# A four-stage image network: from stages over all four images to a pipeline over the images, with another LSTM input projection

## The chip, the cores and the metric

The kernel runs on one core of a Trainium2 chip. The metric is device time in microseconds (us). The core's engines are TensorE (PE in the profile; PEld is its weight load), VectorE (DVE), ScalarE (ACT), GpSimd (POOL) and SyncE (SP), which here only issues DMAs. The engines run their own instruction streams and meet at semaphores.

## The reference

The input x is float32, 4 images × 32 channels × 96 × 96. Four layers follow one another, each of the form `x = x + layer(gn(x))`, where `gn` normalises each channel of each image over its 96 × 96 pixels:

1. Halo attention: blocks of 8 × 8 queries, each against a 14 × 14 window of keys, 4 heads of 8 channels, with a learned bias on the keys; 144 blocks an image.
2. An LSTM with 128 hidden units that runs along the 96 columns, one sequence for each of an image's 96 rows, with a linear layer from 128 back to 32 channels:

```
x_gates = einsum('ntc,gc->ntg', y, W_ih) + b_ih + b_hh
g = xg + h @ W_hh.T          # four gates of 128
c = sigmoid(f) * c + sigmoid(i) * tanh(gg);  h = sigmoid(o) * tanh(c)
out = h @ W_lin.T + b_lin
```

3. A deformable 3 × 3 convolution: a 3 × 3 convolution gives 18 offsets and 9 masks per pixel; each of the 9 taps samples the normalised image at its offset position with bilinear weights (four neighbours), and a 3 × 3 product of 32 × 32 weights follows.
4. A product of each 8 × 8 block with a constant 8 × 8 matrix from the left and from the right.

## The kernel before

Four functions run one behind another, each over all four images at once. The image x stays on chip in float32 for the whole program, as (4 images × 32 channels) partitions × rows × columns, so each image fills 32 of the 128 partitions.

`halo_attention_layer`: groups of six blocks, four images to a step. TensorE projects q, k and v in float32 (`project`: L579 is the q projection, six products of 64 columns, written x12 in the timeline, as a float32 product appears as two matmuls with a load each). The parts of q and k are written as several bfloat16 terms to two DRAM tensors and read back as stacks, by SP's DMAs. Then TensorE computes scores (L597), VectorE takes the row maxima (L473), TensorE turns the scores (L612), ScalarE takes exponentials (L391; one for each pair of turned scores), and TensorE multiplies by v (L627, `sums`). POOL copies windows, splits q and k into bfloat16 terms (L291) and adds the attention to x.

`lstm_layer`: the partition is (image, channel), and a sequence's input must lie on its own partitions beside all other terms, so the normalised image is split into three bfloat16 terms and copied, in five chunks (`CHUNKS`), by 16 SP DMAs a chunk from SBUF to SBUF (L772) into `xs`, where 4 × 32 partitions hold the terms of one image. Two chains of two images each run through 96 steps. Per step, chain and gate there are two bfloat16 products of 192 columns (L927, L928: the input) and a float32 one (L931: the recurrence), all into one PSUM bank; ScalarE takes the gate function with the bias (L838) and the tanh of the cell (L843); VectorE makes the cell (L872 to L876) and the hidden state (L881); the linear layer (L936) and its addition follow a step behind (L888).

`deformable_layer`: ScalarE and TensorE turn the normalised image, row by row, into a DRAM table (`sample_table`) of which one row holds a pixel and its three neighbours (turning L1321, stores on SP L1118); TensorE makes the offsets (L1333), ScalarE adds their bias (L1186), and VectorE turns them (L1245) and makes indices and weights (to L1265). Then come 288 units of 32 pixels by 4 images: nine indirect gathers on POOL (L1145), one for each tap, and on VectorE the weighting (L1279), two adds (L1281, L1283) and a transpose (L1287), into a ring of eight slots; TensorE convolves (L1342) behind every 12 units, and VectorE adds to x.

`block_transform_layer`: row groups are normalised on ScalarE, turned on TensorE (L1496), multiplied by a 128 × 128 matrix (L1505), added and stored.

Every engine's instructions are in program order, written out by hand; there is no planner.

Of the kernel before, what the change touches and what calls it, by code (L numbers as in the profile page):

```python
# [4 lines left out]
F32 = mybir.dt.float32  # L5
BF16 = mybir.dt.bfloat16
# [6 lines left out]
P = 128  # L13
B, C, H, W = 4, 32, 96, 96
HALO = 3
XROWS = HALO + H + 21
GN_EPS = 1e-5
XPARTS = 3
STATS = 24


def instance_stats(eng, x_rows, stats, mean_var, sem, loaded):


    flat = x_rows.rearrange("p h w -> p (h w)")
    n = H * W // 512
    for i in range(n):
        if i % (n // len(loaded)) == 0:
            eng.wait_ge(loaded[i // (n // len(loaded))], 16)
        eng.bn_stats(stats[:, 6 * i:6 * i + 6], flat[:, 512 * i:512 * (i + 1)]).then_inc(sem, 1)  # L30
    eng.wait_ge(sem, n)
    eng.bn_aggr(mean_var, stats[:, 0:6 * n]).then_inc(sem, 1)
    return n + 1


def known_stats(eng, pieces, mean_var, sem):

    eng.bn_aggr(mean_var, pieces[:, :]).then_inc(sem, 1)  # L38
    return 1


def is_first(i):

    return isinstance(i, int) and i == 0


def wait_apart(eng, sem, value, passed):


    eng.wait_ge(sem, value)  # L50
    eng.sem_inc(passed, 1)

# [9 lines left out]
NHB = H // BLOCK  # L62
# [3 lines left out]
NFILL = 6  # L66
MISC = 13


def halo_attention_layer(nc, x_in, x, w_q, w_k, w_v, rel, head_mask, head_rows, identity, k_parts, q_parts,  # L70
                         stats_out):

    ctx = ExitStack()  # L80
    with ctx:
        def sb(name, shape, dt=F32):
            return ctx.enter_context(nc.sbuf_tensor("l0_" + name, shape, dt))

        def sem(name):
            return ctx.enter_context(nc.semaphore("l0_" + name))

        stats = sb("stats", [P, 6 * (H * W // 512)])
        mv = sb("mv", [P, 2])
        std = sb("std", [P, 1])  # L90
        rstd = sb("rstd", [P, 1])
        shift = sb("shift", [P, 1])
        eps = sb("eps", [P, 1])
# [3 lines left out]
        relb = sb("relb", [P, WIN, WIN])  # L97
        hmask = sb("hmask", [P, 2])
        ident = sb("ident", [P, P])
        strip = sb("strip", [P, 2, WIN, SCOLS])  # L100
        xwin = sb("xwin", [P, 2, NB, KEYS])
        k32 = sb("k32", [P, NB, KEYS])
# [13 lines left out]
        def ps(name):  # L116
            return ctx.enter_context(nc.psum_tensor("l0_" + name, [P, 512], F32))
# [1479 lines left out]
```

## Time and profile before

| what | us |
|---|---|
| three runs | 5329.79, 5336.64, 5344.88 (median 5336.64) |
| profiled execution | 5332.1 |
| its span | 5330.1 |
| PE busy | 1727.4 (32%) |
| DVE busy | 1975.6 (37%) |
| ACT busy | 937.3 (18%) |
| POOL busy | 3145.1 (59%) |

The span goes from the first to the last instruction of the profiled execution; its own time has what lies around the span too. An engine's share is its busy time over the span, over all stages. The granted clock (PEclk) is the part of TensorE's full speed that the chip grants: 1.00 is 2.4 GHz and 0.50 is 1.2 GHz; its mean over the span is 0.648.

### The profile page before, as it was taken

The numbers are of one execution on the slowest core, as the hardware profiler recorded it, in microseconds if no ns is written. First come the engines' busy times: TensorE is split into PE (matmuls) and PEld (weight loads), VectorE is DVE, ScalarE is ACT, GpSimd is POOL, SyncE is SP. The second block draws the span as 40 slices with busy tenths as digits, with TensorE's granted clock in tenths as the row PEclk, the third lists the DMA queues.
The fourth block names the chain that finished last, engine by engine and source line by source line (L and its number), as shares of the span: only waits on it lengthen the run. The fifth ranks groups of instructions, "written<-read, shape, count | busy, mean of one in ns | idle before, by whom it ended". The sixth has DMA issues, their size and how long they took to land.

```text
span 5330.1 us, 57786 instructions
## 1 busy us (share of the span) xinstructions
PE 1727.4 (32%) x20016; PEld 1285.6 (24%) x20016; DVE 1975.6 (37%) x3460; ACT 937.3 (18%) x1742; POOL 3145.1 (59%) x3034
## 2 busy tenths in 40 slices
PE   5888888489984010100101010010101010010002
PEld 4767767367762000000000000000000000000002
DVE  4555655666653323232232323232232323223222
ACT  3555555267762000000000000000000000000001
POOL 4333333710003777777777777777777777777773
PEclk9888888799986555555555555555555555555556
DMA  5555555410023111111111111111111111111111
GB/s 171 160 163 167 163 164 155 116 30 0 0 75 114 51 49 47 46 47 47 47 47 47 47 47 47 47 47 48 46 47 47 47 47 47 47 47 47 47 47 62
DMA packets 183774, 369.09 MB, mean 69 GB/s; under 512 B 56888, under 2 KB 81464, under 8 KB 183176
## 3 DMA queue, kind: packets, MB, share of 16 engines
q1 hardware_dynamic: 100616, 196.03, 12.8%
q0 software_dynamic: 82944, 170.04, 11.8%
q8 instruction: 156, 2.56, 0.2%
q14 instruction: 58, 0.48, 0.0%
HBM read 252.59 MB, written 103.23 MB: 67 GB/s over the span
## 4 chain that ended last, share of the span: by engine, by line
issue 69%; DMA 1%; PE 1%; DVE 0%; ACT 0%; SPq 0%; DVEq 0%; ACTq 0%; PEldq 0%
DMA sample_table<-l_tab 1%; PE l_o L1505 0%; PE l_t L1496 0%; DVE l_tab L1224 0%; PE l_tab L1321 0%; DMA l_ident<-identity 0%; SPq L1118 0%; ACT l_strip L1168 0%; ACT L1153 0%; DVE x L1219 0%; SPq L1412 0%; ACT l_tab L1173 0%; ACT l_xr L1432 0%; PE l_out L1321 0%; DVE l_mv L38 0%
## 5 line engine op out<-in xcount | busy, mean ns | idle before, releaser
L1145 POOL DMA_INDIRECT l_got<-sample_table,l_index x2592 | 2675.6, 1032 | 1032.3 <-issue 923.5
L1279 DVE TENSOR_TENSOR l_got<-l_got,l_weight 128x1152 f32<-128x1152 f32 x288 | 395.2, 1372 | 2425.6 <-DMA l_got<-sample_table,l_index 2424.9
L1342 PE MATMUL l_out<-l_turned,l_wout 128*128 128x384 f32 x432 | 200.1, 633 | 3090.8 <-issue 1567.8
L1342 PEld LDWEIGHTS l_out<-l_turned,l_wout 128*128 128x128 f32 x432 | 107.2, 255 | 3200.8 <-issue 1629.2
L1186 ACT ACTIVATE l_ot<-l_off,l_obias 128x768 f32<-128x768 f32 x12 | 10.8, 900 | 3018.1 <-remote 2989.2
L473 DVE TENSOR_REDUCE l_mx<-l_s 128x2 f32<-128x392 f32 x590 | 303.7, 556 | 313.4 <-PE l_s L597 301.6
L931 PE MATMUL l_g<-l_hid,l_whh 128*128 128x192 f32 x1536 | 406.6, 347 | 0.0
L391 ACT ACTIVATE l_pt<-l_st 98x1024 f32<-98x1024 f32 x288 | 292.9, 1021 | 327.9 <-PE l_st L612 327.4
L1127 POOL MEMSET l_cw<- 128x1152 f32 x1 | 1.1, 1062 | 469.6 <-POOLq L693 469.6
L838 ACT ACTIVATE l_gate<-l_g,l_bias 128x192 f32<-128x192 f32 x768 | 271.0, 418 | 40.0 <-PE l_g L931 39.9
L291 POOL CAST l_kp<-l_k 128x1176 bf16<-128x1176 f32 x26 | 30.3, 1167 | 373.6 <-DVE l_k L456 373.6
L931 PEld LDWEIGHTS l_g<-l_hid,l_whh 128*128 128x128 f32 x1536 | 238.5, 196 | 0.3
L1333 PE MATMUL l_off<-l_near,l_cw 128*128 128x384 f32 x432 | 180.2, 544 | 175.0 <-issue 167.8
L627 PE MATMUL l_pv<-l_pt,l_v 98*16 98x64 f32 x9216 | 208.8, 236 | 66.5 <-issue 61.1
L1281 DVE TENSOR_TENSOR l_red<-l_got 128x576 f32<-128x576 f32 x288 | 218.2, 758 | 9.9
L927 PE MATMUL l_g<-l_xs,l_wa 128*128 (+1 forms) x768 | 194.3, 253 | 28.8 <-SPq L765 28.8
L612 PE MATMUL l_st<-l_qst,l_kst 98*98 98x128 bf16 x2312 | 201.0, 237 | 2.4 <-DMA l_qst<-l_mparts 2.4
L597 PE MATMUL l_s<-l_kst,l_qst 96*128 96x196 bf16 x1180 | 173.9, 276 | 65.5 <-issue 55.5
L928 PE MATMUL l_g<-l_xs,l_wb 128*128 (+1 forms) x768 | 192.2, 250 | 0.0
L612 PEld LDWEIGHTS l_st<-l_qst,l_kst 98*98 98x98 bf16 x2312 | 183.1, 140 | 4.3 <-DMA l_qst<-l_mparts 3.1
L627 PEld LDWEIGHTS l_pv<-l_pt,l_v 98*16 98x16 f32 x9216 | 154.6, 104 | 108.2 <-issue 83.4
L1333 PEld LDWEIGHTS l_off<-l_near,l_cw 128*128 128x128 f32 x432 | 89.2, 207 | 247.0 <-issue 202.5
(148 smaller groups left out, 2982.2 us busy)
## 6 DMA issues: line engine op xcount, KB each, us to landing
l_kst<-k_parts SPq DMA_DIRECT2D x51, 882.0 KB, 6.3
l_got<-sample_table,l_index POOLq DMA_INDIRECT x2592
l_qst<-q_parts SPq DMA_DIRECT2D x51, 576.0 KB, 9.0
k_parts<-l_kp SPq DMA_DIRECT2D x26, 882.0 KB, 4.5
sample_table<-l_tab SPq DMA_DIRECT2D x52, 392.0 KB
k_parts<-l_kp SPq DMA_DIRECT2D x26, 588.0 KB, 4.0
q_parts<-l_qp SPq DMA_DIRECT2D x26, 576.0 KB, 4.7
q_parts<-l_qp SPq DMA_DIRECT2D x26, 384.0 KB, 3.8
```

The costliest lines, as they stand in the source:

```text
L391: act.activation(pt[:, slot].rearrange("p k a c n -> p (k a c n)"), st_ps[slot][0:HKEYS, :], ACT.Exp).then_inc(exp_done, 1)
L473: dve.tensor_reduce(mx[:, par, j // 3, 2 * (j % 3):2 * (j % 3) + 2], s_ps[j % 2][:, 0:2 * KEYS].rearrange("p (k n) -> p k n", n=KEYS), AX. ...
L612: mm = pe.matmul(st_ps[slot][0:HKEYS, at:at + P], kst[0:ROWS + 2, half, b // 2, b % 2, pair, blk, HKEYS * chunk:HKEYS * (chunk + 1)], qst[ ...
L627: mm = pe.matmul(pv_ps[32 * h:32 * h + 2 * D, QS * blk:QS * (blk + 1)], v[:, half, 2 * blk + chunk, b, h, :], pt[:, slot, k, h // 2, chunk ...
L838: act.activation(gate[:, c, g, :], gate_ps(c, g), FUNC[g], bias=bias[:, SLICE[g]:SLICE[g] + 1]).then_inc(gates_act[c], 1)
L927: pe.matmul(gate_ps(c, g), wa[:, w], xin, start=True, stop=False)
L931: pe.matmul(gate_ps(c, g), whh[:, w], hid[:, c, s % 2], start=False, stop=True).then_inc(gates_done[c], 1)
L1145: pool.indirect_dma_start(out=got[:, slot, n, :], out_offset=None, in_=table, in_offset=bass.IndirectOffsetOnAxis(ap=at, axis=0)).then_inc ...
L1279: dve.tensor_tensor(corners, corners, w, ALU.mult).then_inc(weighted, 1)
L1281: dve.tensor_tensor(red[:, par], got[:, slot, :, 0:2 * C], got[:, slot, :, 2 * C:4 * C], ALU.add).then_inc(reduced, 1)
L1333: mm = pe.matmul(off_ps[:, 512 * half:512 * half + N], cw[:, tap, :], near[:, top:top + GROUP, dx:dx + W], start=(tap == 0), stop=(tap == ...
L1342: mm = pe.matmul(out_ps[k % 2][:, 0:N], wout[:, n, :], turned[:, k % 2, n, :], start=(n == 0), stop=(n == NTAP - 1))
```

## The change

Nearly the whole file is rewritten. The four functions become one `network`, in which the partition is (part j of 24 rows, channel) of one image: an image fills all 128 partitions, and x holds two images at a time. Each engine runs phases q = 0 to 4. In phase q the block transform of image q − 2 comes first, then attention, LSTM and preparation (sample table, offsets, indices) of image q. At fixed points of phase q, VectorE, and TensorE two points later, does the units and convolutions of image q − 1; a table `DUE` says how many of the 72 units an image has are due by which point:

```
STAGES = (("l3", 4, 4), ("pre", 6, 7), ("l0", 3 * NU, 31), ("l1", W, 60), ("prep", 8, 64))
```

(name, number of points, units due by its end: four points of the transform, six ahead of the attention loop, 72 in it, 96 in the LSTM, one a step, eight in the preparation; the rest follow behind it.) POOL does nothing but some constants at the start and the gathers, six slots ahead at most. What POOL did in attention is on ScalarE (window copies, bfloat16 casts) and VectorE (splits, additions). The load of image q stands on SP behind the store of image q − 2. Statistics come per part, and a small product with a constant matrix takes the mean over an image's four parts (`combine`).

In the LSTM an image's 96 sequences are one chain of 96 columns. The input no longer passes through bfloat16 terms and copies: VectorE writes the normalised image to `xn`, and for each gate and each part j a float32 product of 24 columns takes it from there, with weights of 128 × 128 that are zero outside part j's 32 partitions. The bias enters by a bfloat16 product with rows of ones. The four sums stand in two PSUM banks a step; the tanh gate is one activation, the three sigmoids are one of 288 columns.

The gathers, the four operations of a unit, and the kinds of products in attention and transform stay.

In the diff, the lines taken out are the old copies (SP) and products (TensorE) of `lstm_layer`; of those put in, `inputs`, `recurrence` and the loop over t are TensorE's, `point` is VectorE's, the loop with the gathers POOL's, and the loop over q VectorE's, with TensorE's alike.

```diff
...
-                for b in range(B):
-                    for row, piece in enumerate((0, 1, 2, 0)):
-                        sp.dma_start(xs[32 * row:32 * row + 32, b, first:last, :],
-                                     part[32 * b:32 * b + 32, k % 2, piece, 0:last - first, :]).then_inc(stacked[k], 16)
...
-                    pe.matmul(gate_ps(c, g), wa[:, w], xin, start=True, stop=False)
-                    pe.matmul(gate_ps(c, g), wb[:, w], xin, start=False, stop=False)
-                    pe.matmul(gate_ps(c, g), whh[:, w], hid[:, c, s % 2], start=False, stop=True).then_inc(gates_done[c], 1)
...
+                def inputs(t):
+                    tt = W * p + t
...
+                    wait(pe, g_act, tt - 1)
+                    wait(pe, ifo_act, tt - 1)
+                    for n, g in enumerate((2, 0, 1, 3)):
+                        w = slice(HID * g, HID * (g + 1))
+                        dst = g_ps[t % 2][:, 0:W] if n == 0 else ifo_ps[t % 2][:, W * (n - 1):W * n]
+                        pe.matmul(dst, bw[0:96, w], ones[0:96, :], start=(n < 2), stop=False, skip_group_check=True)
+                        for j in range(J):
+                            mm = pe.matmul(dst[:, R * j:R * (j + 1)], wih[:, j, w], xn[:, t, :], start=False, stop=(t == 0), skip_group_check=True)
...
+                def recurrence(t):
+                    tt = W * p + t
+                    pe.wait_ge(hid_done, tt)
+                    for n, g in enumerate((2, 0, 1, 3)):
...
+                        mm = pe.matmul(dst, whh[:, w], hist[:, (t - 1) % HIST, :], start=False, stop=True, skip_group_check=True)
...
+                inputs(0)
+                for t in range(W):
+                    if t > 0:
+                        recurrence(t)
+                    if t + 1 < W:
+                        inputs(t + 1)
+                    if t % LIN == 0 and t > 0:
+                        linear(t // LIN - 1)
+                    point(p)
...
+            def point(q):
+                i = point_count[q]
+                point_count[q] += 1
+                while units_done[q] < DUE[q][i]:
+                    unit(q - 1, units_done[q])
+                    units_done[q] += 1
+                while i >= LAG_ADD and GUNITS * (groups_added[q] + 1) <= DUE[q][i - LAG_ADD]:
+                    add_group(q - 1, groups_added[q])
+                    groups_added[q] += 1
...
+            for p in range(B):
+                pool.wait_ge(tab_stored, 16 * len(TSTORES) * (p + 1))
+                for u in range(UNITS):
+                    uu = UNITS * p + u
+                    if u % CH == 0:
+                        pool.wait_ge(index_ready, NCH * p + u // CH + 1)
+                    wait(pool, reduced, uu - RING + 1)
...
+                    for n in range(NTAP):
+                        at = index[:, u // CH, u % CH, n:n + 1].bitcast(U32)
+                        pool.indirect_dma_start(
+                            out=got[:, uu % RING, n, :], out_offset=None, in_=tables[p],
+                            in_offset=bass.IndirectOffsetOnAxis(ap=at, axis=0)).then_inc(gathered[uu % RING], 16)
...
+            for q in range(B + 1):
+                if q >= 2:
+                    transform(q - 2)
+                elif q < 2:
+                    for i in range(4):
+                        point(q)
+                if q < B:
+                    attention(q)
+                    lstm(q)
+                    prepare(q)
+                while point_count[q] < len(DUE[q]):
+                    point(q)
+                if q < B:
+                    pixel_math(q, 2)
+            transform(B - 1)
```

## Rows read from the trace of the kernel before

**Rows 1.** The page's slices: POOL's busy tenths in 40 equal parts of the span.

```profile
POOL 4333333710003777777777777777777777777773
```

**Rows 2.** By stage: stretch, length, busy (x instructions) of PE, PEld, DVE, ACT, POOL, PEclk, DMA share, GB/s.

```profile
88.00:978.00 890.00, 735.48 (x14617) 624.46 (x14615) 510.42 (x1030) 454.47 (x536) 320.28 (x360) 0.86 0.59 165
978.00:1110.00 132.00, 54.27 (x324) 41.31 (x325) 93.77 (x72) 32.27 (x85) 94.95 (x34) 0.67 0.37 83
1110.00:1554.00 444.00, 435.40 (x3518) 335.18 (x3517) 267.10 (x751) 324.75 (x892) 0.00 (x0) 1.00 0.00 0
1554.00:1664.70 110.70, 78.96 (x313) 44.56 (x314) 51.64 (x128) 60.37 (x138) 3.98 (x5) 0.74 0.61 196
1664.70:5293.00 3628.30, 356.71 (x813) 184.22 (x811) 1002.41 (x1398) 24.95 (x32) 2675.56 (x2592) 0.54 0.17 47
5293.00:5330.10 37.10, 27.52 (x222) 27.18 (x222) 13.98 (x29) 23.92 (x39) 0.10 (x1) 0.85 0.34 135
```

**Rows 3.** Line 1145, gathers: shortest/median/longest ns, first to last start.

```profile
L1145 POOL DMA_INDIRECT l_got<-sample_table,l_index x2592: 940/949/2134, 1664.7 to 5265.6; - x200
```

**Rows 4.** Waits: who waited at which line, for what: total us, times, longest.

```profile
POOL l_got L1145 <- issue: 923.5, 2582, 1.3
```

**Rows 5.** Groups by line, a unit on DVE: busy us, mean ns | idle before.

```profile
L1279 DVE TENSOR_TENSOR l_got<-l_got,l_weight 128x1152 f32<-128x1152 f32 x288 | 395.2, 1372 | 2425.6 <-DMA l_got<-sample_table,l_index 2424.9 <-DVE l_weight L1265 0.4
L1281 DVE TENSOR_TENSOR l_red<-l_got 128x576 f32<-128x576 f32 x288 | 218.2, 758 | 9.9
L1287 DVE STREAM_TRANSPOSE l_turned<-l_samp 128x288 f32<-128x288 f32 x288 | 137.7, 478 | 10.2 <-DVE l_samp L1283 0.2
L1283 DVE TENSOR_TENSOR l_samp<-l_red 128x288 f32<-128x288 f32 x288 | 131.8, 458 | 10.6 <-DVE l_red L1281 0.6
```

**Rows 6.** Line 391, exponentials, columns as in Rows 3.

```profile
L391 ACT ACTIVATE l_pt<-l_st x288: 1003/1023/1026, 79.1 to 966.9; 98x1024 f32<-98x1024 f32 x144
```

**Rows 7.** Timeline of PE: start us, length us, line, operation, count in a run.

```profile
228.29 1.06 PE L612 MATMUL l_st<-l_qst,l_kst 98*98 98x128 bf16 x8
229.15 2.77 PE L579 MATMUL l_misc<-l_strip,l_wq 128*128 128x64 f32 x12
...
564.10 1.51 PE L579 MATMUL l_misc<-l_strip,l_wq 128*128 128x64 f32 x12
...
5320.45 1.50 PE L1505 MATMUL l_o<-l_kron,l_xt 128*128 128x128 f32 x12
```

**Rows 8.** Line 579, the q projections' matmuls, columns as in Rows 3.

```profile
L579 PE MATMUL l_misc<-l_strip,l_wq x312: 272/413/473, 36.1 to 937.4; 128*128 128x64 f32 x156
```

**Rows 9.** Short stretches with TensorE's granted clock, columns as in Rows 2.

```profile
228.50:235.00 6.50, 6.50 (x89) 6.01 (x91) 1.79 (x4) 2.52 (x4) 0.00 (x0) 0.50 0.96 213
564.10:565.50 1.40, 1.40 (x15) 1.37 (x13) 1.12 (x3) 1.02 (x1) 0.08 (x1) 1.00 0.29 93
897.40:904.00 6.60, 6.60 (x72) 6.08 (x74) 2.08 (x4) 2.07 (x3) 0.00 (x0) 0.50 0.77 178
1003.00:1006.50 3.50, 3.50 (x15) 2.96 (x16) 0.00 (x0) 1.25 (x1) 3.35 (x3) 0.50 0.00 0
1006.60:1012.00 5.40, 2.41 (x18) 1.86 (x17) 4.58 (x3) 1.30 (x4) 5.26 (x3) 1.00 0.00 0
```

**Rows 10.** Timeline of PE where the LSTM begins, columns as in Rows 7.

```profile
1003.24 0.90 PE L931 MATMUL l_g<-l_hid,l_whh 128*128 128x192 f32 x2
1003.93 0.37 PE L927 MATMUL l_g<-l_xs,l_wa 128*128 128x192 bf16 x1
```

**Rows 11.** Groups by line, the LSTM on ACT and DVE, columns as in Rows 5.

```profile
L838 ACT ACTIVATE l_gate<-l_g,l_bias 128x192 f32<-128x192 f32 x768 | 271.0, 418 | 40.0 <-PE l_g L931 39.9
L881 DVE TENSOR_TENSOR l_hid<-l_gate,l_tcell 128x192 f32<-128x192 f32 x192 | 105.6, 550 | 89.9 <-ACT l_tcell L843 89.9
```

**Rows 12.** Timeline of PE and DVE behind the table, columns as in Rows 7.

```profile
1638.80 14.85 PE L1333 MATMUL l_off<-l_near,l_cw 128*128 128x384 f32 x36 [3.21 <-ACT l_near L1179]
1654.68 0.98 DVE L1245 STREAM_TRANSPOSE l_raw<-l_ot 128x768 f32<-128x768 f32 x1 [16.92 <-ACT l_ot L1186]
```

More of the change, by code:

```diff
@@ L14 @@
 B, C, H, W = 4, 32, 96, 96
+J = 4
+R = H // J
 HALO = 3
-XROWS = HALO + H + 21
+XR = R + 2 * HALO
 GN_EPS = 1e-5
[L18 to L51, printed above, removed]
 BLOCK = 8
@@ new lines, with due_units @@
+MISC = misc_order()
+NM = len(MISC)
+MISC_NUMBER = {use: n for n, use in enumerate(MISC)}
+STAGES = (("l3", 4, 4), ("pre", 6, 7), ("l0", 3 * NU, 31), ("l1", W, 60), ("prep", 8, 64))
+def due_units(phase):
+    if phase == 0:
+        return [0] * sum(n for _, n, _ in STAGES)
+    due, done = [], 0
+    for name, n, upto in STAGES:
+        if phase < B or name == "l3":
+            due += [done + (upto - done) * (i + 1) // n for i in range(n)]
+            done = upto
+    return due + list(range(done + 1, UNITS + 1)) + [UNITS] * 6
@@ L1136, in _ @@
[L1136 to L1147 removed]
+            n = 0
@@ L1298, in _ @@
[L1298 to L1307 removed]
+                dve.wait_ge(index_ready, n + 1)
+                dve.sem_inc(chain, (n + 1) * MATH - k)
@@ new lines, in convolve, with point @@
+            def convolve(p, k):
+                n = NGRP * p + k
+                pe.wait_ge(samp_turned, GUNITS * (n + 1))
+                wait(pe, rows_added, n - 1)
+                for tap in range(NTAP):
+                    mm = pe.matmul(out_ps[k % 2], wout[:, tap, :], turned[:, k % 2, tap, :], start=(tap == 0), stop=(tap == NTAP - 1))
+                mm.then_inc(convolved, 1)
+            def point(q):
+                i = point_count[q]
+                point_count[q] += 1
+                while i >= LAG_CONV and GUNITS * (groups_done[q] + 1) <= DUE[q][i - LAG_CONV]:
+                    convolve(q - 1, groups_done[q])
+                    groups_done[q] += 1
@@ new lines, in _ @@
+            pe.wait_ge(consts_in, 16 * 7)
+            pe.wait_ge(later_in, 16 * 8)
+            pe.wait_ge(pv_zero, 1)
+            for q in range(B + 1):
+                if q >= 2:
+                    transform(q - 2)
+                else:
+                    for i in range(4):
+                        point(q)
+                if q < B:
+                    attention(q)
+                    lstm(q)
+                    prepare(q)
+                while point_count[q] < len(DUE[q]):
+                    point(q)
@@ L1533 @@
+            transform(B - 1)
 def kernel(**inputs):
```

2293 lines of the change are left out of this document (1085 added, 1208 removed).

## The prediction

> **What bounds the kernel now.** I read the slices of the page first, then the busy time by stage. Four stages stand one behind another: attention to 978 us, the LSTM to 1554, the sample table to 1664.7, the gathers to 5293, the block transform to the end [rows 1, 2]. In the gather stage, 3628 of 5330 us, POOL is busy 2676 us and every other engine little; the reader sees it in the POOL digits, and that nearly all of them are alike. Two more views say what holds POOL: its gathers start from 1664.7 to 5265.6 us, 2592 of them, so one each 1.390 us and nine (a unit) each 12.5 us [rows 3]; and in the list of waits POOL waited for "issue" (2582 times, at most 1.3 us), while DVE waited 2425 us for the gathers [rows 4, 5]. So 288 units × 12.5 = 3600 us of POOL are a floor that the change doesn't move, and the other 1700 us are work that uses POOL little. The LSTM is the one stage where TensorE is busy nearly all the time (435 of 444 us) [rows 2].
>
> **The change part by part.** Images are no longer worked four at a time through each stage. Each runs alone (partition = part of 24 rows, channel) through attention, LSTM and table, and its 72 units run under the next image's stages. So there are five phases: phase 0 without gathers, phases 1 to 3 with the units of the image before, phase 4 with the last 72 units and two transforms.
>
> *Gathers and units.* Same count, same index form: 12.5 us a unit on POOL. On DVE a unit is 1.372 + 0.758 + 0.458 + 0.478 = 3.07 us [rows 5], about 3.3 with gaps, issued at fixed points: 7 units up to the start of the attention loop, 24 in it, 29 in the LSTM, 4 in the table stage, 8 behind it. POOL can run six units ahead.
>
> *Attention.* 288 exponentials start from 79.1 to 966.9 us [rows 6]: 3.09 us per step of two blocks, 72 steps an image. POOL's copies, splits and adds (320 us in this stage) go to ACT and DVE; DVE's 510 us become at most 830, 1.8 to 2.9 us a step [rows 2]. I take 2.4, under TensorE's 3.1, so phase 0 pays 72 × 3.3 = 238 us. In phases 1 to 3 every third step has a unit on DVE; 2.4 + 3.3 = 5.7 us is late for TensorE, whose two score banks DVE frees. By these rows 280, by POOL's pace 24 × 12.5 = 300; I take 308, and 280 to 345 as bounds, the upper one if TensorE's clock falls in the stalls. Start to loop: 79 us before; now about 85 (larger constants, but no way through POOL). In phase 1 POOL's seven units set it, 75; in phases 2 and 3 a transform (37 us for all four images, [rows 2]), the store of its rows and the load of x, queued on SP behind that store, come on top, 95. End of loop and the combination of statistics over the four parts: 10.
>
> *LSTM.* Before, one step serves all four images with two chains; now 96 steps per image, 384 in all, one chain of 96 columns. Per step TensorE issues 4 bfloat16 bias products, 16 float32 products of 128x128 weights with 24 columns, 4 float32 recurrence products of 96 columns, and every fourth step the linear layer. Before, 96 steps from 1003 to 1554 us served all four images at 5.7 us each [rows 2, 10]. What a short float32 product costs is the core. It is two loads and two matmuls. Six products of 64 columns (x12) take 1.51 us at 564 us, the first matmul's own length off (0.272, the shortest of its line, [rows 8]): 1.24/11 = 0.113 a pair; twelve with 128 columns at 5320 take 1.50, the same 0.112 [rows 7]. So 64 and 128 columns cost the same: the load of 128 float32 columns sets the pair, and 24 columns save nothing: 0.226 us a product. The same six at 229 us take 2.77: (2.77 − 0.41)/11 = 0.214 a pair, 0.43 a product [rows 7, 8]. The difference is the clock: 1.00 at 564, 0.50 at 229 [rows 9].
>
> Which of the two levels, 2.4 or 1.2 GHz, will the LSTM have? Before, it has 2.4 throughout [rows 2]; it began at 1.2 with products of 192 columns, a float32 one 0.69 us (1003.24 to 1003.93, [rows 10]), and had 2.4 from 1006.6 on [rows 9]. But from 228.5 to 235 us TensorE was busy for the whole 6.5 us with weight loads nearly throughout (6.01), a good part of them these 64-column products, and stayed at 1.2; six more such stretches are alike, the last from 897.4 to 904 [rows 9]. Being busy with loads and short products didn't raise it there, and products of 192 columns did at 1003. The new LSTM's products are shorter still, 24 columns behind each load, and it begins after a pause for the statistics. I take 1.2 GHz for it.
>
> The Trainium skill, "TensorE: Matmul & The Clock Gate" (Why this matters for your kernels), has it that a TensorE kept busy without idle gaps gets 2.4 GHz. By that rule this LSTM, never idle, would run at the full level, the first rival below; the stretches of [rows 9] at 1.2 speak against it.
>
> At 1.2 GHz a step is 16 × 0.43 = 6.85, recurrence 4 × 0.43 = 1.71 (load-bound too), bias at most 4 × 0.13 (eight bfloat16 products in 1.06 us, [rows 7]) = 0.5, linear 0.2 (four products each fourth step: 4 × 0.43/4 at most, and they stand side by side): 9.25 us. The chain from the last recurrence product to the new hidden state (three activations of at most 0.42, three DVE operations of at most 0.55 us, [rows 11], 2.9 in all) lies beneath the 7.35 us of the next step's input and bias products, and a unit fits in what DVE has left of a step, 6.3 us. The new wait for a landed unit stands on DVE ahead of the next step's three operations; POOL is ahead there, so it is met. At 2.4 GHz that cover is thin: 2.0 us are left to a unit's 3.3, which could cost 29 × 1.3 = 38 us an image. In phases 1 to 3 the convolutions (9 float32 products of 192 columns, 9 × 0.69 = 6.2 us by [rows 10], five per LSTM) add 0.3 a step, less some 17 us for the moments at 2.4 that such long products buy. Phase 0: 96 × 9.25 + 12 = 900; later 96 × 9.55 + 12 − 17 = 912. What goes: the split and the sixteen copies per chunk of the normalised image to partition groups, with the stretch 978 to 1110 in which TensorE was busy only 54 of 132 us [rows 2], about 80 us once.
>
> *Table, offsets.* Table turning and stores took 84 of the 110.7 us (1554 to 1638.8, [rows 2, 12]) for four images, 21 each; first offsets 14.9 us, and index math 9 (from 1655.7, where its turned offsets end, to the first gather at 1664.7) [rows 2, 3, 12]. Per image: statistics 5, turning 20, offsets 15, ot 1, two maths 18, and 3 of the second offsets: 62, with four units 75. The third offsets and math follow at the phase's end: 21 in phase 0, where no units cover the offsets, 10 later.
>
> *Rest of the units.* With the LSTM so long, POOL stands six units ahead at its end, waiting for DVE. Four more follow in the table stage; the last two make 26 us of waiting.
>
> **Sum**, against the profiled execution's 5332.1 us (5330.1 of span and 2.0 around it; the median of the runs, 5336.6, is 0.1% above). Phase 0: 85 + 238 + 10 + 900 + 62 + 21 = 1316. Phase 1: 75 + 308 + 10 + 912 + 75 + 26 + 10 = 1416. Phases 2 and 3: 1436 each. Phase 4: 72 × 12.5 + 30 (last group, statistics, transform, store) = 931. Together 1316 + 1416 + 2872 + 931 + 2 = **6537, say 6540 us**, 23% slower.
>
> **Rivals.**
> 1. *The clock stays at 2.4 GHz in the LSTM* (the other side: faster). Step: 16 × 0.226 + 4 × 0.226 + 0.26 + 0.1 = 4.9, with convolutions 5.0. Phase 0 loses 420 us, phases 1 to 3 417 each: 6540 − 1671 = **4870 us**, or some 110 more where units are late. For it: TensorE never idles there, and the old LSTM held 2.4. Against: [rows 9]. It decides where 1208/1671 = 72% of the LSTM's steps run at 2.4; from there the kernel is faster.
> 2. *Loads cost less behind 24 columns.* Nearest row of a cheaper pair: the bfloat16 ones, at 1.06/8 = 0.13 at 1.2 GHz [rows 7], 0.24 a product as a mean guess: 3.0 us a step less, 384 × 3.0 = 1150, **5390 us**, still not faster. Against: 64 and 128 columns cost the same.
> 3. *All lies under the gathers*: phase 0 at 2.4 GHz, 896, plus 288 × 12.5 plus 30: **4530 us**. It needs a step of 29 × 12.5/96 = 3.8 us; sixteen products alone are 3.6 at the full clock, recurrence 0.9. Against it nearly everything.
> A slower gather beside attention's transfers (the DMA engines are 59% busy there, 17% under the gathers, [rows 2]) would lengthen a phase by little, as POOL waits later; it is in the range.
>
> **How the numbers follow.** Forecast 0.84, rival 1 0.11, rival 2 0.03, rival 3 0.02. The forecast's own bounds: attention ±110 over three phases, the step ±0.3 us × 384 = ±115, table stages and starts ±60, the last 72 units ±40: 6200 to 6900. That leaves out rivals 1 to 3 and 0.05 of the forecast, so the range is 6200 to 6900. About 0.3% is what a measurement of this kernel tells from no change: faster 0.13, same 0.01, slower 0.86.
>
> **What would show it.** Granted clock 0.50 in the long stretches between attention and table; float32 pairs 0.21 us apart there (0.11 would be rival 1, clearly less rival 2); steps of 9 to 9.6 us; POOL idle in the LSTM until DVE frees a slot, and gap-free only in phase 4; TensorE nearly always busy in the LSTM. Gathers far from 1.39 us, or attention loops over 345 us, would break the sum elsewhere. The forecast is wrong if the LSTM runs mostly at 2.4 GHz.

## The result: 32% slower, and the profile after

The changed kernel takes 7043.99 us (median of 8 runs, 7029.28 to 7049.72), the kernel before 5338.83 us beside it; the ratio is 1.3189, 95% interval [1.3174, 1.3203]. The profiled execution took 7027.3 us, its span 7024.9. So the direction was forecast and the size was not: 6540 us was the forecast, 6200 to 6900 its range.

The page's slices of the kernel after, which answer to [rows 1], with TensorE and its granted clock beside POOL:

```profile
PE   6899997366799997266699999256599999310001
POOL 0000002544322224644322223644422222667775
PEclk9655556556555556555555555556555555655555
```

The 9s of TensorE are the four LSTMs, one for each image, at a clock of 5 tenths. POOL, which was busy evenly in [rows 1], now has its gathers spread thin under the next image's work, and only the last 72 units (the 6s and 7s at the end) run densely.

By stage, columns as in Rows 2: the attention loops of images 0 and 1, the LSTMs of images 0 and 1, what lies between the LSTM of image 1 and the loop of image 2, and the rest behind the last LSTM:

```profile
63.90:271.90 208.00, 178.38 (x3532) 144.71 (x3536) 143.88 (x282) 120.40 (x224) 0.00 (x0) 0.89 0.50 152
293.70:1144.90 851.20, 849.62 (x4356) 840.96 (x4356) 92.97 (x316) 89.60 (x286) 0.00 (x0) 0.50 0.00 1
1341.00:1831.00 490.00, 309.04 (x3635) 231.33 (x3635) 223.33 (x394) 123.52 (x224) 223.11 (x231) 0.59 0.33 95
1857.70:2707.00 849.30, 847.74 (x4428) 839.14 (x4428) 179.18 (x438) 88.71 (x286) 237.93 (x252) 0.52 0.08 20
2707.00:2974.50 267.50, 99.04 (x366) 74.69 (x366) 117.79 (x211) 41.10 (x66) 161.61 (x162) 0.61 0.31 92
5976.00:7024.00 1048.00, 151.92 (x560) 126.67 (x560) 316.79 (x483) 31.09 (x53) 725.86 (x711) 0.56 0.19 52
```

The reader is to see two things. TensorE is busy for 849.6 of the LSTM's 851.2 us and has 0.50 throughout, where the old LSTM had 1.00 [rows 2]. And the same attention work takes 208 us without gathers and 490 us with them: TensorE is busy 309 us instead of 178, mostly since its clock falls from 0.89 to 0.59 (178 × 0.89/0.59 = 269; another 25 us are the convolutions), and idle for 181 us instead of 30.

The rows of the loops start at the load of the exponentials' table, the first instruction of their line; the first exponential itself starts 13 us later in image 0 and 24 to 31 us later in the others. The prediction counted a loop from its first exponential, and so does this table of the stages against its sum:

| stage | forecast | measured |
|---|---|---|
| start to first loop | 85 | 77 |
| loop of image 0 | 238 | 195 |
| loops of images 1 to 3, each | 308 (280 to 345) | 466, 464, 460 |
| loop's end, statistics and LSTM: image 0; later, each | 910; 922 | 873; 876, 876, 876 |
| LSTM to next loop: image 0; later, each | 158; 206 | 221; 295, 299 |
| behind the last LSTM | 1042 | 1049 |

The three loops are 465 us over the forecast and are the largest miss; the stages between are 245 over, the LSTMs 176 under, and start, first loop and end together 45 under. In tenths, 465.4 + 244.9 − 175.9 − 44.6 = 489.8, the distance from 6537 to 7027.

One LSTM step without gathers, timeline of TensorE, columns as in Rows 7 (L1300 recurrence, L1288 bias, L1290 input):

```profile
601.73 1.87 PE L1290 MATMUL bank<-xn,wih 128*128 128x24 f32 x8
603.42 2.00 PE L1300 MATMUL bank<-hist,whh 128*128 128x96 f32 x8
605.21 0.29 PE L1288 MATMUL bank<-ones,bw 96*128 96x96 bf16 x1
605.30 1.87 PE L1290 MATMUL bank<-xn,wih 128*128 128x24 f32 x8
```

Eight matmuls of 24 columns go from 601.73 to 603.42: 0.211 us each, against 0.214 worked out from 64 columns in [rows 7, 8]. Four gates of them, with 0.06 to 0.09 us for each bias product and 1.79 for the recurrence, make the 8.81 us that a step takes.

What TensorE waited for in the loops; the first line is from the loop of image 0, the others from that of image 1:

```profile
PEld bank L1222 <- issue: 8.9, 24, 1.7
...
POOL got L499 <- DVE red L763: 224.3, 23, 37.0
PEld bank L1222 <- issue: 137.2, 151, 14.6
PE bank L1222 <- issue: 102.3, 116, 14.5
```

"issue" means that nothing in the profile held the instruction: as far as it shows, TensorE had it to do and didn't start it. It comes in 116 pieces for 102.3 us, one of them 14.5 us long and most under 1.2. Where they lie shows in the timelines, of TensorE:

```profile
1524.40 1.06 PE L1207 MATMUL bank<-qst,kst 98*98 98x128 bf16 x8
1525.39 0.40 PE L1222 MATMUL bank<-pt,v 98*16 98x64 f32 x5
1526.32 0.30 PE L1222 MATMUL bank<-pt,v 98*16 98x64 f32 x2 [0.53 <-issue]
1527.02 0.26 PE L1222 MATMUL bank<-pt,v 98*16 98x64 f32 x1 [0.41 <-issue]
1527.74 0.41 PE L1222 MATMUL bank<-pt,v 98*16 98x64 f32 x4 [0.45 <-issue]
1529.16 0.37 PE L1222 MATMUL bank<-pt,v 98*16 98x64 f32 x3 [1.01 <-issue]
...
1535.50 0.64 PE L1222 MATMUL bank<-pt,v 98*16 98x64 f32 x32
```

and of POOL, a row of nine gathers of which the first and the last stand:

```profile
1519.28 0.94 POOL L499 DMA_INDIRECT got<-sample_table,index  x1 [6.65 <-DVE red L763]
...
1529.27 0.94 POOL L499 DMA_INDIRECT got<-sample_table,index  x1 [0.30 <-issue]
```

A block's 32 matmuls (L1222) take 0.64 us at 1535; at 1525 they mostly come one to five at a time, 0.7 or 1.4 us apart, and take 7 us. Such a crawl mostly begins some 4 to 7 us after a row of gathers begins and ends some 2 us behind it; in the loop of image 1 nearly each of the rows has one. POOL itself isn't late: its gathers take what they took in [rows 3] (median 944 ns), and it waits 224 us for VectorE.

### The profile page after: what moved, and what is told of

It reads as the page before. It is cut to its first block, busy times and chain, and to the rows that moved or that the text cites. A ratio compares the mean times of both kernels' runs of the same rounds, so it can differ in the third digit from the quotient of the medians.

```text
span 7024.9 us, 82239 instructions
## 1 busy us (share of the span) xinstructions
PE 4999.9 (71%) x34112; PEld 4584.6 (65%) x34112; DVE 2121.3 (30%) x4245; ACT 1036.3 (15%) x2333; POOL 2544.8 (36%) x2607
## 4 chain that ended last, share of the span: by engine, by line
PE 63%; issue 14%; POOL 9%; DVE 7%; another core or an unknown queue 4%; ACT 1%; DMA 1%; SPq 0%; ACTq 0%; POOLq 0%; DVEq 0%
PE bank L1290 36%; PE bank L1300 10%; POOL got L499 9%; PE bank L1222 4%; PE bank L1122 2%; PE bank L1350 2%; PE bank L1288 2%; PE bank L1207 2%; PE bank L1193 2%; DVE mx L835 1%; PE bank L1157 1%; PE bank L1170 1%; DVE got L761 1%; PE bank L1164 1%
## 5 line engine op out<-in xcount | busy, mean ns | idle before, releaser
L499 POOL DMA_INDIRECT got<-sample_table,index x2592 | 2537.5, 979 | 4416.8 <-DVE red L763 2411.4
L1290 PE MATMUL bank<-xn,wih 128*128 128x24 f32 x12288 | 2684.1, 382 | 0.0
L1290 PEld LDWEIGHTS bank<-xn,wih 128*128 128x128 f32 x12288 | 2668.9, 325 | 3.3
L1300 PE MATMUL bank<-hist,whh 128*128 128x96 f32 x3040 | 741.1, 423 | 0.0
L1300 PEld LDWEIGHTS bank<-hist,whh 128*128 128x128 f32 x3040 | 670.8, 323 | 25.5 <-issue 25.5
L1222 PE MATMUL bank<-pt,v 98*16 98x64 f32 x9216 | 367.6, 279 | 315.4 <-issue 312.7
L761 DVE TENSOR_TENSOR got<-got,weight 128x1152 f32<-128x1152 f32 x288 | 389.4, 1352 | 659.7 <-DMA got<-sample_table,index 659.5
L1222 PEld LDWEIGHTS bank<-pt,v 98*16 98x16 f32 x9216 | 224.6, 121 | 445.2 <-issue 423.9
L582 ACT ACTIVATE pt<-bank 98x512 f32<-98x512 f32 x576 | 336.3, 596 | 1048.9 <-remote 534.5
L1288 PEld LDWEIGHTS bank<-ones,bw 96*128 96x128 bf16 x1536 | 407.6, 265 | 5.4 <-issue 5.4
L1288 PE MATMUL bank<-ones,bw 96*128 96x96 bf16 x1536 | 399.1, 260 | 5.1 <-issue 3.8
```

The costliest lines, as they stand in the source:

```text
L499: pool.indirect_dma_start(out=got[:, uu % RING, n, :], out_offset=None, in_=tables[p], in_offset=bass.IndirectOffsetOnAxis(ap=at, axis=0)) ...
L582: act.activation(pt[:, n % SLOTS].rearrange("p a c n -> p (a c n)"), st_ps[n % SLOTS][0:HKEYS, :], ACT.Exp).then_inc(exp_done, 1)
L761: dve.tensor_tensor(corners, corners, w, ALU.mult).then_inc(weighted, 1)
L1222: mm = pe.matmul(pv_ps[32 * h:32 * h + 2 * D, QS * blk:QS * (blk + 1)], v[:, G % 2, 2 * blk + chunk, j, h, :], pt[:, n % SLOTS, h // 2, ch ...
L1288: pe.matmul(dst, bw[0:96, w], ones[0:96, :], start=(n < 2), stop=False, skip_group_check=True)
L1290: mm = pe.matmul(dst[:, R * j:R * (j + 1)], wih[:, j, w], xn[:, t, :], start=False, stop=(t == 0), skip_group_check=True)
```

## The experiments

Loops are given from the load of the exponentials' table to the last exponential's start, images 1 to 3; the kernel after has 490, 492, 490 us, and 208 in image 0.

**Units out of the loops** (`a_no_units`, timed)

```diff
-STAGES = (("l3", 4, 4), ("pre", 6, 7), ("l0", 3 * NU, 31), ("l1", W, 60), ("prep", 8, 64))
+STAGES = (("l3", 4, 4), ("pre", 6, 7), ("l0", 3 * NU, 7), ("l1", W, 60), ("prep", 8, 64))
```

> The units that stood in the attention loop (7 to 31 of each image) stand in the LSTM instead; everything is computed. The loops of images 1 to 3 took 490 us, the one of image 0, without gathers, 208. Theory 1 (beside gathers TensorE's instructions come late: "issue" waits of TensorE 102 us in the loop of image 1, and 9 us of its weight load in that of image 0) and theory 2 (a unit on VectorE makes the scores late, TensorE waits for it, and the clock falls): both say that the loops go back to 208 to 230 us at a clock of 0.85 or more, and the time to 7044 - 3 x 270 = some 6230 us, as 53 units of 12.5 us fit under an LSTM of 849 us. Theory 3 (images 1 to 3 differ in something else, the queues of stores and loads on SP or the semaphores): loops of more than 400 us.

Loops of 218, 224, 226 us; LSTMs of images 1 to 3 898, 904, 893 us, some 50 longer; 6389.25 us, ratio to before 1.1976 [1.1908, 1.2044]. The loops fall by 264 to 272 us; from the first exponential they take 193 to 199, as image 0 does (195). So what they had over image 0 belongs to units and gathers, and theory 3 is out. The time is 160 us over the expected 6230, as the LSTMs got longer.

**Gathers without VectorE's work, and VectorE's work without gathers** (`b_no_unit_work`, `c_no_gathers`)

```diff
 dve.wait_ge(gathered[slot], 16 * NTAP * (uu // RING + 1))
+if 7 <= u < 31:
+    if i == 0:
+        wait(dve, convolved, NGRP * p + k - 1)
+    for done in (weighted, reduced, summed, samp_turned):
+        dve.sem_inc(done, 1)
+    return
```

> Left out: VectorE's four operations of the 24 units in each attention loop; it waits for a unit's gathers and frees the slot, so gathers run in the loop as before. Theory 1 (instruction supply beside gathers): the loops stay between 380 and 490 us, with TensorE's "issue" waits of 80 us or more each. Theory 2 (VectorE's work): 208 to 250 us at a clock of 0.85, few "issue" waits.

```diff
+if 7 <= u < 31:
+    pool.sem_inc(skipped, 1)
+    continue
 for n in range(NTAP):
...
-dve.wait_ge(gathered[slot], 16 * NTAP * (uu // RING + 1))
+if 7 <= u < 31:
+    dve.wait_ge(skipped, 24 * p + u - 6)
...
```

> Left out: the 24 x 9 gathers of the units in each attention loop; VectorE does these units' four operations on what the slots hold. Theory 1 (instruction supply beside gathers): the loops take at most 208 + 24 x 3.3 = 287 us, "issue" waits of TensorE 20 us or less. Theory 2 (VectorE's work, and the clock that falls with it): 400 to 490 us at a clock of 0.6.

With gathers alone: 483, 482, 477 us. With VectorE's work alone: 357, 346, 353, between the two theories' loops (287 and 400), of which the last 90 us had gathers again (units 31 to 36, whose slots were free by then) and with them crawls. The loop of image 1 of the first, columns as in Rows 2:

```profile
1343.00:1826.00 483.00, 279.92 (x3622) 205.75 (x3623) 155.72 (x299) 122.67 (x224) 226.26 (x234) 0.66 0.34 97
```

VectorE's 155.72 us are near what it has without units (143.88 in image 0), and the loop is as long as with them. So gathers alone do it, and theory 2 falls as the main cause; units without indirect gathers cost some 100 us (below), more than the 70 of the prediction (308 − 238).

**What of a gather does it.** Five kernels change only what POOL does in the place of units 13 to 36 of images 0 to 2, those beside attention. Plain loads of the same rows (`k_plain_loads`):

```diff
+if 13 <= u < 37 and p < B - 1:
+    pool.dma_start(got[:, uu % RING, n, :], tables[p][P * n:P * (n + 1), :]).then_inc(gathered[uu % RING], 16)
+    continue
```

> Left out: the gathers that POOL issues beside attention (units 13 to 36 of images 0 to 2) are replaced by plain loads of 128 table rows of 512 bytes from the same queue, into the same slots with the same semaphores. Theory (what holds the attention loop up is something that only an indirect gather does): loops of 350 us, as with no gathers in them, TensorE's "issue" waits under 60 us. Rival (the transfers into the slots themselves, 128 small rows at a time): loops of 430 to 490 us.

Loops of 321, 319, 323 us. The DMA queues in the first of them (packets, MB, share of the 16 engines):

```profile
q1 hardware_dynamic: 15856, 31.06, 31.8%
q0 software_dynamic: 7360, 15.09, 17.4%
```

The plain loads go by the same queue q0 as the gathers, with the same bytes. The Trainium skill, "DMA: Bandwidth & Descriptors" (SWDGE vs HWDGE vs iDMA), has it that GpSimd's DMAs, direct and indirect, all get their descriptors from software; the row agrees, and so that alone doesn't slow TensorE. But nine loads took POOL only 4.7 us. Eighteen half loads a unit (`r_plain_twice`) take it 9.2 us:

```diff
+if 13 <= u < 37 and p < B - 1:
+    pool.dma_start(got[0:64, uu % RING, n, :], tables[p][P * n:P * n + 64, :]).then_inc(gathered[uu % RING], 16)
+    pool.dma_start(got[64:P, uu % RING, n, :], tables[p][P * n + 64:P * (n + 1), :]).then_inc(extra[uu % RING], 16)
+    continue
...
```

> Left out: the gathers beside attention (units 13 to 36 of images 0 to 2); in place of each, two plain loads of 64 table rows from POOL's queue into the same slot, so 18 loads a unit. Nine plain loads took POOL some 4.7 us a unit, no longer than TensorE went on at full pace in a row of gathers (4 to 5 us); 18 take some 9 us, near the 11 us of nine gathers. Theory A (only indirect gathers hold TensorE up): loops of 320 to 350 us, as with nine plain loads. Theory B (any row of DMAs that POOL makes in software does, once it lasts longer than those 4 to 5 us): loops of 400 us or more.

Loops of 319, 322, 323 us: theory A. A POOL that fills slots instead (`o_fills`):

```diff
+if 13 <= u < 37 and p < B - 1:
+    for n in range(NTAP):
+        pool.memset(got[:, uu % RING, :, :], 0.0).then_inc(skipped, 1)
+        pool.wait_ge(skipped, NTAP * (24 * p + u - 13) + n + 1)
+    continue
...
```

> Left out: the gathers that POOL issues beside attention (units 13 to 36 of images 0 to 2); in place of each, POOL fills the unit's slot with zeros, 1152 columns, which takes it about as long (1.06 us by the fill of this size before the change). Theory (it is the gathers, not a busy POOL): loops of 320 to 350 us, as with plain loads or none, few "issue" waits. Rival (a POOL that is busy in SBUF for 24 x 9 us is enough): loops of 430 to 490 us.

326, 324, 321 us, with POOL busy for 231.9 us of the first: a busy POOL is out. Gathers of 32 bytes a row (`h_short_rows`) and of 32 rows (`l_few_rows`):

```diff
-    out=got[:, uu % RING, n, :], out_offset=None, in_=tables[p],
+    out=got[:, uu % RING, n, 0:8], out_offset=None, in_=tables[p].rearrange("r (a c) -> (r a) c", c=8),
```

> The same gathers beside attention (units 13 to 36 of images 0 to 2) read 32 bytes a row instead of 512; what is gathered is other data. Theory (the number of gathers and their rows count, not the bytes): loops stay at 450 to 490 us. Rival (the bytes moved beside attention's own transfers count): loops of 380 us or less.

```diff
-at = index[:, u // CH, u % CH, n:n + 1].bitcast(U32)
+at = index[0:32, u // CH, u % CH, n:n + 1].bitcast(U32)
...
-    out=got[:, uu % RING, n, :], out_offset=None, in_=tables[p],
+    out=got[0:32, uu % RING, n, :], out_offset=None, in_=tables[p],
```

> The same gathers beside attention, each of 32 rows in place of 128; the other rows of a slot keep what they held. Theory A (what counts is the rows, each a descriptor of its own, that POOL makes in software): with a quarter of them loops of 350 us or less. Theory B (each gather counts, whatever its rows): loops of 450 to 490 us. Between: both.

490, 492, 495 us and 503, 504, 502 us. Fewer bytes or rows don't shorten the loops; it is each indirect gather as such. Of 32 rows it still takes POOL 865 ns (median), of 128 rows 944.

**Where TensorE issues many short instructions elsewhere** (`j_small_products`)

```diff
+if p < 2 and 16 <= t < 48:
+    for i in range(256):
+        pe.matmul(misc_ps[0:16, 0:1], bw[0:96, 0:16], ones[0:96, 0:1], start=True, stop=True)
```

> Added: in steps 16 to 47 of the LSTMs of images 0 and 1, 256 bfloat16 products of one column into a bank that nobody reads. No gathers run under the LSTM of image 0; under that of image 1 they do. Theory (beside gathers TensorE gets its instructions late, which shows where it issues many short ones): those steps take clearly longer in image 1 than in image 0, by 5 us or more each burst of nine gathers, with "issue" waits of TensorE; the plain steps behind them don't. Rival (it is attention's kind of products, its waits on ScalarE and VectorE, or its transfers): the same time a step in both images, within 0.5 us.

The steps 16 to 47 of images 0 and 1, columns as in Rows 2:

```profile
432.00:915.00 483.00, 482.93 (x9370) 473.96 (x9367) 30.06 (x103) 29.28 (x93) 0.00 (x0) 0.50 0.01 3
2206.00:2772.00 566.00, 504.22 (x9435) 489.93 (x9432) 61.29 (x149) 29.46 (x94) 84.92 (x90) 0.51 0.05 13
```

A step takes 15.6 us on average without gathers and 18.2 with them; some of that is the convolutions (TensorE is busy 504 us instead of 483). Of the ten steps with a row of gathers nine take 22 to 25 us and one 18.5; two with convolutions take 19 to 20, the others 15 to 16 as in image 0, and the plain steps behind them some 8.9 in both images. So it isn't attention's kind of work.

What differs from stage to stage is how soon the crawl begins. From a row's first gather to the first wait of TensorE for "issue" over 0.25 us, TensorE starts 43 to 70 matmuls in these steps, 48 to 105 in the attention loop of image 1 of the kernel after, and 66 to 111 in the LSTM of image 1 of `a_no_units`; for these it takes 1.6, 6 and 17 us (medians). In the LSTM of image 1 of the kernel after none of 28 rows has such a wait: a row of nine is over in 11 us, and 44 matmuls take 8.8. In the same LSTM of `a_no_units`, where gathers of two units sometimes follow without a pause, all eight rows of eighteen have it, and five of 35 rows of nine. It looks as if TensorE had some tens of instructions at hand and were given few new ones while gathers are issued; that is an estimate from these counts, and no run tests it by itself.

**The LSTM's load-bound products** (`g_two_steps`, timed)

```diff
-pe.matmul(dst, bw[0:96, w], ones[0:96, :], start=(n < 2), stop=False, skip_group_check=True)
+pe.matmul(pairs[m % 2][:, at:at + 2 * W], bw[0:96, w], ones[0:96, :], start=(n % 2 == 0), stop=False, skip_group_check=True)
 for j in range(J):
-    mm = pe.matmul(dst[:, R * j:R * (j + 1)], wih[:, j, w], xn[:, t, :], start=False, stop=(t == 0), skip_group_check=True)
+    mm = pe.matmul(pairs[m % 2][:, at + 2 * R * j:at + 2 * R * (j + 1)], wih[:, j, w],
+                   xn[:, t:t + 2, :].rearrange("p e r -> p (e r)"), start=False, stop=(m == 0), skip_group_check=True)
...
```

> The input products of the LSTM are made for two steps at once: 16 float32 products of 48 columns and 4 bias products of 192 for each two steps, in place of 16 of 24 and 4 of 96 for each; the same sums, the three sigmoid gates and the tanh gate wait for all four gates. Theory (the weight load sets a short product's cost, 0.42 us at 1.2 GHz, whatever its columns): a step falls by 8 x 0.42 from 8.8 to 5.4 us, LSTMs of 530 us, time 7044 - 4 x 320 = some 5760 us, clock still 0.50 there. Rival (columns or sequencing set it): a step of 7 us or more, time over 6400 us.

A step of 5.36 us (median), LSTMs of 521, 532, 532, 533 us, 5763.05 us, ratio 1.0797 [1.0765, 1.0828]. Eight matmuls of 48 columns take 1.83 us (a line below), of 24 columns 1.87: columns cost nothing up to 48, which fits a price set by the load.

**The clock in the LSTM** (`e_long_products`, timed, and `m_kick`)

```diff
+pe.matmul(misc_ps[:, :], bw[0:96, 0:HID], bw[0:96, :], start=True, stop=True)
```

> Added: behind each gate's input products in the LSTM one bfloat16 product of 512 columns into a bank that nobody reads, four a step; all else is computed as before. Theory (the LSTM's load-bound products alone don't raise the clock, long ones do): granted clock near 1.00 in the LSTMs, a step of 4.9 + 4 x 0.22 = 5.8 us instead of 8.9, LSTMs of some 560 us, and the time 7044 - 4 x 290 = some 5880 us, less if the clock rises behind the LSTM too. Rival (the level is not set by what TensorE does there): clock 0.50, a step of 8.8 + 4 x 0.45 = 10.6 us, time some 7700 us.

Clock 0.50 to 0.52, LSTMs of 1001 and 993 us, 7619.21 us, ratio 1.4281 [1.424, 1.4322]: the rival's outcome. Four long products a step didn't raise the clock. Three in each gate's place, and sixty ahead of the LSTM:

```diff
+for i in range(60):
+    pe.matmul(misc_ps[:, :], bw[0:96, 0:HID], bw[0:96, :], start=True, stop=True)
 inputs(0)
...
+for i in range(3):
+    pe.matmul(misc_ps[:, :], bw[0:96, 0:HID], bw[0:96, :], start=True, stop=True)
```

> Added: 60 bfloat16 products of 512 columns ahead of each LSTM and twelve in each step (four a step alone had left the clock at 0.50); all else is computed as before. Theory (a clock once raised by an unbroken row of long products holds while long ones are a large part of the work): granted clock near 1.00 in the LSTMs, a step of 4.9 + 12 x 0.22 = 7.5 us, less than the 8.8 without them, time some 6600 us. Rival (the rest of the LSTM pulls it down again, or nothing raises it there): clock 0.50, a step of 8.8 + 12 x 0.39 = 13.5 us, time some 8800 us.

The theory's outcome came in image 0, the rival's in images 1 to 3. A stretch of the LSTM of image 0 and four of image 1, columns as in Rows 2:

```profile
500.00:800.00 300.00, 300.00 (x2400) 240.64 (x2399) 40.64 (x139) 39.59 (x126) 0.00 (x0) 1.00 0.00 1
1722.00:1758.00 36.00, 36.00 (x287) 28.85 (x287) 8.42 (x22) 4.05 (x13) 7.67 (x9) 1.00 0.05 14
1758.00:1761.00 3.00, 1.29 (x9) 1.16 (x7) 0.00 (x0) 0.16 (x2) 0.83 (x1) 0.87 0.15 44
1761.00:1800.00 39.00, 39.00 (x159) 29.62 (x159) 5.82 (x14) 2.80 (x10) 8.49 (x9) 0.50 0.05 16
1914.00:2332.00 418.00, 413.19 (x1835) 317.83 (x1835) 60.55 (x146) 28.97 (x93) 83.94 (x89) 0.54 0.05 14
```

In image 0 the clock stays at 2.4 GHz for the whole LSTM: a step takes 7.1 us with twelve long products more in it, where it took 8.8 without them, and the LSTM 690 us instead of 851. In images 1 to 3 the clock had 2.4 GHz for the first 45 us, and then for 17 to 21 us behind each pair of convolutions: 13.8 us a step at 1.2 GHz, 1263 to 1265 us an LSTM, 8168.75 us in all. So the same work ran at either level for hundreds of us. What parts the images is the gathers, which image 0 hasn't. Each of the 15 falls in the three LSTMs stands at a crawl, as at 1758: TensorE, busy without a gap until then, is idle for 1.6 to 2.5 us in pieces at the end of a row of gathers, and the clock falls in that stretch or at most 1.4 us behind it. That the crawl is what makes it fall was not tested by a run of its own.

**A pace for the gathers** (`q0_none`, `q8_paced`, `q12_paced`, `q16_paced`, all on `g_two_steps`, timed). With 0, 8, 12 or 16 units in each loop, POOL waits for TensorE's steps before each gather there:

```diff
+PACED = 8
-STAGES = (("l3", 4, 4), ("pre", 6, 7), ("l0", 3 * NU, 31), ("l1", W, 60), ("prep", 8, 64))
+STAGES = (("l3", 4, 4), ("pre", 6, 7), ("l0", 3 * NU, 7 + PACED), ("l1", W, 60), ("prep", 8, 66))
...
+step = freed + 1 + 8 * n // PACED
+if p < B - 1 and step < 3 * NU:
+    pool.wait_ge(st_done, NB * NU * (p + 1) + 2 * step + 2)
```

> Input products for two steps at once, and no units between the start and the end of the attention loops (they stand in the LSTM: units 8 to 58); all is computed. The loops fall from 490 to some 222 us as where the units were moved before; the LSTM's 51 units take 51 x 12.5 = 640 us of POOL, more than its own 532. Time 5763 - 3 x 268 + 3 x 110 = some 5290 us; if what is left of the units adds itself fully behind (72 x 12.5 us of each image outside the loops), 5440 us.

> As before, but 8 units in each attention loop, and POOL's gathers there paced by TensorE's progress, one gather for each of the 72 steps, not nine in a row. Theory (TensorE crawls only where a long row of gathers outlasts the instructions that it has at hand): loops of at most 222 + 8 x 3.3 = 250 us, time some 5130 us, faster than the kernel before the change. Rival (every gather beside attention costs its share, 272 us / 216 = 1.26 us, however it is spaced): loops of 222 + 72 x 1.26 = 313 us, time some 5330 us.

> The same with 12 units in each loop, three gathers for two steps. Theory: loops of at most 222 + 12 x 3.3 = 262 us, time some 5100 us. Rival: loops of 222 + 108 x 1.26 = 358 us, time some 5400 us.

> The same with 16 units in each loop, two gathers a step. Theory: loops of at most 222 + 16 x 3.3 = 275 us, time some 5080 us; where two gathers a step already leave TensorE too little time between them, loops between that and the rival's. Rival: loops of 222 + 144 x 1.26 = 403 us, time some 5450 us.

| units in the loop | loop of image 1 | LSTM of image 1 | time | ratio to before |
|---|---|---|---|---|
| 24, in rows of nine (`g_two_steps`) | 489 | 532 | 5763.05 | 1.0797 [1.0765, 1.0828] |
| 0 | 226 | 797 | 5829.75 | 1.0918 [1.0896, 1.0940] |
| 8, paced | 259 | 737 | 5695.40 | 1.0672 [1.0654, 1.0690] |
| 12, paced | 297 | 713 | 5693.97 | 1.0657 [1.0629, 1.0686] |
| 16, paced | 323 | 705 | 5663.27 | 1.0606 [1.0585, 1.0627] |

A paced unit costs the loop (259 − 226)/8 = 4.1 to (323 − 226)/16 = 6.1 us, one in a row of nine (489 − 226)/24 = 11.0. A unit without indirect gathers costs (321 − 218)/24 = 4.3 (`k_plain_loads` against `a_no_units`). So with one gather for each step the crawl is all but gone: TensorE's waits for "issue" from the first exponential on are 22 us with 8 units, 17 with none and 127 in rows of nine; with 16 units they are 44. The theory's 3.3 us a unit was too low, and the rival's loops (313, 358, 403) are too long. The times missed both, mostly because all of them took the LSTM to be free of the crawl: 51 units in 797 us (`q0_none`) are 15.6 us a unit, not 12.5. In its timeline a step beside three units' gathers in a row (27, from 1366.96 to 1400.88) shows why, columns as in Rows 7:

```profile
1389.05 0.24 PE L1299 MATMUL pair<-xn,wih 128*128 128x48 f32 x1 [1.11 <-issue]
1390.45 0.24 PE L1299 MATMUL pair<-xn,wih 128*128 128x48 f32 x1 [1.16 <-issue]
...
1409.32 1.83 PE L1299 MATMUL pair<-xn,wih 128*128 128x48 f32 x8
```

One matmul every 1.4 us or more, where eight take 1.8 us without gathers: the crawl, now in the LSTM. What the loop was spared came back there. None of these beats the kernel before.

## Why the prediction was wrong

The step that failed is the attention loop of images 1 to 3: "By these rows 280, by POOL's pace 24 × 12.5 = 300; I take 308, and 280 to 345 as bounds". It counted a unit's VectorE time, POOL's pace and a falling clock, and put what gathers cost TensorE at nothing without a reason. Measured from the first exponential are 466, 464 and 460. Units without indirect gathers make 290 to 303 us (`k_plain_loads`, `r_plain_twice`, `o_fills`), inside its bounds; what is missing is a term of some 170 us a loop, the crawl of TensorE beside rows of indirect gathers. It named loops over 345 us as what would break its sum, but its only allowance beside the gathers was for "A slower gather beside attention's transfers"; the gather was not slower (median 944 ns, 949 before), TensorE was.

The profile before did show this, in lines that the prediction didn't read. The 36 matmuls of the first offsets, ahead of all gathers, take 14.85 us [rows 12]. Beside gathers, of TensorE:

```profile
1952.84 8.87 PE L1333 MATMUL l_off<-l_near,l_cw 128*128 128x384 f32 x27
1962.32 0.48 PE L1333 MATMUL l_off<-l_near,l_cw 128*128 128x384 f32 x1 [0.61 <-issue]
1964.42 0.48 PE L1333 MATMUL l_off<-l_near,l_cw 128*128 128x384 f32 x1 [1.62 <-issue]
...
1984.02 0.80 PE L1333 MATMUL l_off<-l_near,l_cw 128*128 128x384 f32 x1 [2.70 <-issue]
```

The last nine come one every 2 to 4 us, and the set takes 32 us; each of the ten sets beside gathers takes 31 to 33, with eight or nine such waits. The convolutions there, 18 matmuls each with long pauses between them, show no such waits. It cost nothing in that kernel, as TensorE had under 360 us of work in 3628 us of gathers [rows 2], but the change puts 49 matmuls a step of attention, one step behind another, beside gathers.

- *LSTM at 1.2 GHz*: right, 0.50 and 0.52 over the four. The argument from [rows 9], busy with loads and short products and yet at 1.2, held. It also shows inside one LSTM of the kernel after, where a convolution's long products raise the clock and the LSTM's own lower it again, columns as in Rows 2:

```profile
2210.00:2213.00 3.00, 3.00 (x32) 3.00 (x31) 2.58 (x5) 0.28 (x1) 0.00 (x0) 1.00 0.00 0
2213.00:2216.00 3.00, 3.00 (x24) 3.00 (x23) 2.21 (x8) 0.94 (x3) 1.86 (x2) 0.74 0.11 27
2216.00:2219.00 3.00, 3.00 (x17) 3.00 (x17) 0.29 (x1) 0.00 (x0) 2.08 (x4) 0.50 0.16 44
2219.00:2225.00 6.00, 6.00 (x36) 5.66 (x36) 0.00 (x0) 0.25 (x1) 4.54 (x5) 0.50 0.21 55
```

  TensorE is busy without a gap through all four rows, and its clock falls. The Trainium skill, "TensorE: Matmul & The Clock Gate" (Why this matters for your kernels), has busy without gaps as the condition for 2.4 GHz; these rows differ, and the measurement decides. What the level depends on besides is open: in image 0 of `m_kick` the LSTM with twelve long products a step held it, and in `e_long_products` four a step, from 1.2 GHz, didn't raise it.
- *16 products of 0.43 us*: right, 0.42 (8 matmuls in 1.69 us). Rival 2, cheaper loads, is out by `g_two_steps`. The mean step came out at 8.96 (851.2/95) instead of 9.25, mostly since the bias products cost 0.06 to 0.09 us each, not 0.13. Convolutions added nothing in sum (849 us with, 851 without), for 0.3 us a step less 17 us forecast.
- *VectorE under TensorE in the loop of image 0*: right in kind, 195 us for 238, 2.7 us a step instead of 3.3.
- *Between LSTM and next loop*: the second term that was too small, 295 and 299 for 206, and 221 for 158 ahead of image 1; part of it is hidden in the total by the LSTMs, which came out shorter. It is not broken down here. One stretch of it looks like the same fault on another engine. Timeline of VectorE and TensorE at the end of the units under image 1:

```profile
2822.23 0.48 DVE L769 STREAM_TRANSPOSE turned<-samp 128x288 f32<-128x288 f32 x1
2822.76 6.13 PE L1122 MATMUL bank<-turned,wout 128*128 128x192 f32 x18 [37.41 <-DVE turned L769]
2848.30 0.36 DVE L775 TENSOR_TENSOR x<-bank,x 128x192 f32<-128x192 f32 x1 [25.59 <-issue]
```

  VectorE stood 25.6 us. The convolution that it adds ended at 2828.89; for the 19.4 us behind that the profile shows nothing to wait for. Such a wait, 20 to 26 us in all, comes once an image. That this is the gathers' doing too was not tested.
- *The last 72 units*: right, 1049 for 1042.
- Rival 1 did not come (clock 0.50), nor rival 3.

## What to carry to other kernels

Before work is put under indirect gathers, look in the trace at hand for what runs beside them already (here the offset products, 15 us alone and 32 beside gathers), and count the instructions that each engine must start while a row of gathers lasts, not only its busy time. In these runs TensorE started some 45 to 110 matmuls and then crawled, so a stage with 17 a us (attention) lost most of each row, and one with 5 a us (the plain LSTM) nothing beside a row of nine, but some beside eighteen. Spacing the gathers helps: one for each step of attention cost next to nothing there. And where many products share the time that a weight load takes, put more columns behind each load, here two steps at once, before anything is overlapped: that alone gave 1281 of the 1705 us back.

## What the hardware showed that was not expected

- A row of nine indirect gathers on POOL (11 us) held TensorE in attention to a few matmuls every 0.7 us (one to five in the lines shown), whatever the gathers' bytes (512 or 32 a row) and rows (128 or 32); plain DMAs from the same queue for 9.2 us a unit and fills of the same length did not. Which part of a gather does it, and by what path, is open. The instruction queues moved nearly the same in loops with and without gathers (29 and 28 packets in the larger one).
- The same LSTM, with twelve long products a step, ran at 2.4 GHz for 690 us in one image and at 1.2 for most of 1265 us in the next three, so that adding work to it made it faster (851 to 690 us) or slower. All 15 falls of the clock stand at waits of 1.6 to 2.5 us at the end of a row of gathers.
